# Attention scores in 64x64 tiles over 192 keys, and the sequence loop written out

## What was changed

Each score matmul becomes two, one for each half of the queries. Each uses 64 rows and 64 columns of the array; with a predecessor window it streams the 192 keys that the 64 queries can see, and in a first window 64 or 128. K is kept for all four windows of a sequence, so the key range is contiguous and one mask serves all windows. The parts of the score banks that no matmul writes now are cleared once with zeros; VectorE still reads the full width, and the mask covers them. The hardware loops over the body are written out by Python's own loop.

```diff
-        mask = sb("mask", [P, 2, 2 * P])
+        mask = sb("mask", [P, 2 * P])
...
-            kT = sb("kT", [P, IC, 2, P])
+            kT = sb("kT", [P, IC, NW, P])
...
-                with eng.Fori(0, ITER - 1) as i:
+                for i in range(ITER - 1):
                     for st in own_order(body, later):
                         one(st, i)
...
+                    pe.wait_ge(cleared, 4)
...
-                            n = 2 * P if w else P
+                            k0 = (w - 1) * P if w else 0
                             for hh in range(2):
-                                for par in range(2):
-                                    head = head_of(2 * st["g"] + par, hh)
-                                    r = slice(DH * par, DH * par + DH)
-                                    mm = pe.matmul(sc[(g + par) % 4][:, hh, 0:n], qT[r, head // 2, :],
-                                                   kT[r, head // 2, :, :].rearrange("p a b -> p (a b)")[:, 0:n],
-                                                   start=True, stop=True)
-                                    if hh == 1:
-                                        mm.then_inc(s_full, 1)
+                                for half in range(2):
+                                    a0, a1 = (half * QH, half * QH + 3 * QH) if w else (0, (half + 1) * QH)
+                                    for par in range(2):
+                                        head = head_of(2 * st["g"] + par, hh)
+                                        r = slice(DH * par, DH * par + DH)
+                                        mm = pe.matmul(sc[(g + par) % 4][half * QH:(half + 1) * QH, hh, a0:a1],
+                                                       qT[r, head // 2, half * QH:(half + 1) * QH],
+                                                       kT[r, head // 2, :, :].rearrange("p a b -> p (a b)")[:, k0 + a0:k0 + a1],
+                                                       start=True, stop=True)
+                                        if hh == 1 and half == 1:
+                                            mm.then_inc(s_full, 1)
...
-                            slots = [(w % 2, win % 4)] + ([(1 - w % 2, (win - 1) % 4)] if w else [])
+                            slots = [(1, win % 4), (0, (win - 1) % 4)] if w else [(0, win % 4)]
...
+                    for k in range(4):
+                        v.memset(sc[k], 0.0).then_inc(cleared, 1)
```

More of the change, by code:

```diff
@@ L42 @@
 MW = K + E
-N_MADE = 18
+N_MADE = 16
 L = 2
@@ L48 @@
 HID = D * 4 * 2 // 3
+QH = P // 2
 HJ = [P] * ((HID - P // 2) // P) + [(HID - P // 2) % P, P // 2]
@@ L577, in _ @@
                     pool.memset(below[:, :], 0.0).then_inc(made, 1)
-                    pool.memset(mask[:, :, :], 0.0).then_inc(made, 1)
+                    pool.memset(mask[:, :], 0.0).then_inc(made, 1)
                     pool.memset(earlier[:, :], 1.0).then_inc(made, 1)
@@ L586, in _ @@
                               ).then_inc(made, 1)
-                    pool.wait_ge(made, N_MADE - 7)
+                    pool.wait_ge(made, N_MADE - 5)
                     pool.affine_select(out=earlier[:, :], in_=earlier[:, :], compare_op=ALU.is_gt, fill=0.0,
@@ L595, in _ @@
                                        base=0, pattern=[[1, K]], channel_multiplier=-1).then_inc(made, 1)
-                    for par in range(2):
[L597 to L603, removed]
+                    cur, prev = mask[:, P:2 * P], mask[:, 0:P]
+                    pool.affine_select(out=cur, in_=cur, compare_op=ALU.is_ge, fill=MASKED, base=0,
+                                       pattern=[[-1, P]], channel_multiplier=1).then_inc(made, 1)
+                    pool.affine_select(out=prev, in_=prev, compare_op=ALU.is_ge, fill=MASKED, base=0,
+                                       pattern=[[1, P]], channel_multiplier=-1).then_inc(made, 1)
                     n = [0]
@@ L1357, in build @@
             edge = sem("edge")
+            cleared = sem("cleared")
             summed = sem("summed")
@@ L1462, in _ @@
                         one(st, 0, fetch_first=st["kind"] == "pick" and st["pick"] == 0)
-                    with sp.Fori(0, ITER - 1) as i:
+                    for i in range(ITER - 1):
                         wait_full(sp, body[0]["use"] - 1, i)
@@ L1681, in one @@
                                 o = wait_full(a, u + k, i)
-                                dst = kT[:, :, st["win"] % 2, :] if k else qT[:, :, :]
+                                dst = kT[:, :, w, :] if k else qT[:, :, :]
                                 a.copy(dst, o[:, :].rearrange("p (c t) -> p c t", c=IC)
@@ L1829, in one @@
                                     ins = v.tensor_tensor_reduce(
-                                        prob[:, g % 4, hh, 0:n], sc[g % 4][:, hh, 0:n], mask[:, w % 2, 0:n], -1.0, 3.0e38,
+                                        prob[:, g % 4, hh, 0:n], sc[g % 4][:, hh, 0:n], mask[:, 2 * P - n:2 * P], -1.0, 3.0e38,
                                         ALU.add, ALU.min, nm[:, g % 4, hh:hh + 1])
```

## What the kernel has to compute

```python
bq = q.reshape(b, h, w, WINDOW, d) * QK_SCALE
bk, bv = (look_around(bk), look_around(bv))      # the window before, then its own: 256 keys
sim = jnp.einsum('bhwid,bhwjd->bhwij', bq, bk)
mask = (i < j) | (i > j + WINDOW) | (j == -1)
sim = jnp.where(mask, -jnp.finfo(sim.dtype).max, sim)
attn = jax.nn.softmax(sim, axis=-1)
out = jnp.einsum('bhwij,bhwjd->bhwid', attn, bv)
```

## The kernel as it stood

| | before |
|---|---|
| time, median of 3 runs | 1814.92 us (1814.35 to 1815.34) |
| the profiled execution's span | 1816.9 us |
| TensorE matmuls busy | 1683.9 us (93%), 8519 instructions |
| TensorE weight loads busy | 1011.6 us (56%) |
| VectorE busy | 1078.9 us (59%) |
| ScalarE busy | 908.6 us (50%) |
| score matmuls, 256 columns | 768, busy 98.1 us, mean 392 ns |
| score matmuls, 128 columns | 256, busy 18.6 us, mean 285 ns |
| share of TensorE in the chain that ended last | 73% |

### One profiled run, no edit

The page is one execution under the profiler, slowest core; times in us unless marked ns, Lnnn a source line. Parts: engine busy times, 40 slices in busy tenths (PEclk is TensorE's granted clock), DMA queues, the critical chain, the costliest instruction groups (busy, mean ns, idle before and its releaser), DMA issues.

```text
span 1816.9 us, 28033 instructions
## 1 busy us (share of the span) xinstructions
PE 1683.9 (93%) x8519; PEld 1011.6 (56%) x8521; DVE 1078.9 (59%) x2980; ACT 908.6 (50%) x2193; POOL 171.0 (9%) x278
## 2 busy tenths in 40 slices
PE   5879997799999999899999998999999999999996
PEld 2468885455555555455555554555555555555565
DVE  7763333566666666467666665666666656566652
ACT  2213332466464646374746473647473737474731
POOL 5024432010100010000100010001000000000000
PEclk8759998799999999999999999999999999999998
DMA  7724443010000010100000101001001000000000
GB/s 232 279 61 143 128 124 102 29 48 1 27 10 1 1 61 10 37 1 16 21 1 1 53 19 37 1 5 32 1 1 47 1 24 1 1 1 1 1 24 12
DMA packets 59078, 72.31 MB, mean 40 GB/s; under 512 B 16628, under 2 KB 44872, under 8 KB 58808
## 3 DMA queue, kind: packets, MB, share of 16 engines
q1 hardware_dynamic: 50088, 58.77, 9.8%
q0 software_dynamic: 5344, 10.72, 2.4%
q10 hardware_dynamic: 3504, 1.06, 0.2%
HBM read 50.61 MB, written 19.92 MB: 39 GB/s over the span
## 4 chain that ended last, share of the span: by engine, by line
PE 73%; DVE 5%; issue 3%; ACT 3%; DMA 0%; POOL 0%; ACTq 0%; DVEq 0%; POOLq 0%
PE pj L1523 18%; PE pj L1611 17%; PE pj L1617 8%; PE pj L1589 6%; PE sp L1547 5%; PE ob L1572 5%; PE sp L1557 4%; PE pj L1531 3%; PE pj L1513 1%; PE pj L1581 1%; DVE ssum L1806 1%; DVE direct L1816 1%; PE pj L1595 1%; PE pj L1599 1%; PE pj L1623 1%
## 5 line engine op out<-in xcount | busy, mean ns | idle before, releaser
L1523 PE MATMUL pj<-wqkv,xT 128*128 128x512 f32 x768 | 348.4, 604 | 6.1 <-issue 5.5
L1611 PE MATMUL pj<-xsq,w 128*128 128x512 f32 (+3 forms) x748 | 325.2, 579 | 7.0 <-DVE hid L1890 4.5
L1692 ACT ACTIVATE prob<-prob,nm 128x256 f32<-128x256 f32 (+1 forms) x512 | 239.2, 469 | 65.9 <-DVE nm L1829 65.7
L1523 PEld LDWEIGHTS pj<-wqkv,xT 128*128 128x128 f32 x768 | 146.3, 194 | 179.7 <-issue 179.7
L1829 DVE CUSTOM_DVE_ANT_0 prob<-sp,mask 128x256 f32<-128x256 f32 (+1 forms) x512 | 167.9, 384 | 112.5 <-issue 112.5
L1611 PEld LDWEIGHTS pj<-xsq,w 128*128 128x128 f32 (+1 forms) x748 | 135.4, 191 | 137.0 <-issue 128.1
L1557 PEld LDWEIGHTS sp<-ident,prob 128*128 128x128 f32 x896 | 107.7, 142 | 91.7 <-issue 71.0
L1572 PE MATMUL ob<-pT,vv 128*64 128x128 f32 x1792 | 120.6, 280 | 28.0 <-DVE pT L1425 21.7
L1617 PE MATMUL pj<-hid,w 128*128 128x512 f32 (+3 forms) x340 | 140.5, 568 | 1.2 <-DVE hid L1890 1.2
L1557 PE MATMUL sp<-ident,prob 128*128 128x128 f32 x896 | 128.9, 276 | 12.4 <-ACT prob L1692 12.2
L1795 DVE TENSOR_TENSOR direct<-qkraw,tabs 128x1024 f32<-128x1024 f32 x64 | 78.3, 1223 | 90.9 <-ACT qkraw L1663 90.9
(11 more groups left out here) (301 smaller groups left out, 2268.5 us busy)
## 6 DMA issues: line engine op xcount, KB each, us to landing
w1x<-w_folded SPq DMA_DIRECT2D x72, 128.0 KB, 2.6
slots_y<-yt SPq DMA_DIRECT2D x36, 256.0 KB, 2.2
x1tok<-in_x_dram SPq DMA_DIRECT2D x10, 512.0 KB, 4.3
w1m<-in_L_ffn_w_dram SPq DMA_DIRECT2D x8, 512.0 KB, 6.8
w2m<-in_L_ffn_w_dram SPq DMA_DIRECT2D x8, 512.0 KB, 8.8
x_after_moe<-x1tok SPq DMA_DIRECT2D x8, 512.0 KB
x1out<-x_after_moe SPq DMA_DIRECT2D x8, 512.0 KB, 3.5
out_dram<-x1out SPq DMA_DIRECT2D x7, 512.0 KB, 2.9
```

The costliest lines, as they stand in the source:

```text
L1523: mm = pe.matmul(o[:, :], xs(s, c, w * P, P), wqkv[:, l, c, k * INNER:(k + 1) * INNER], start=(c == 0), stop=(c == DC - 1))
L1611: mm = pe.matmul(o[0:P if j == NJ - 1 else HJ[j], 0:tn], cols, h[:, c, t0:t1], start=(c == 0), stop=(c == DC - 1))
L1692: ins = a.activation(prob[:, g % 4, hh, 0:n], prob[:, g % 4, hh, 0:n], ACT.Exp, bias=nm[:, g % 4, hh:hh + 1], scale=-1.0, accum_out=rs[:, ...
```

## Measured

New time over old: 0.9939, so faster.

The kernel after takes 1803.71 us (median of 4 runs, 1802.45 to 1805.7) against 1814.63 us before in the same comparison. The ratio is 0.9939, with a 95% interval of 0.9926 to 0.9952: 11.1 us faster, between 8.7 and 13.4. The profiled execution of after spans 1803.9 us, that of before 1816.9. One execution of one kernel further down ran at a mean granted clock of 0.555, where the others had about 0.96, and took 2885.41 us; its time is left out.

The account below looks back on a forecast made before the run. The prediction took TensorE, busy for 93% of the span, to set the pace. From 1814.9 us it took 9 for scores and 11 for the loop and added 1 for setup: about 1796 us, range 1781 to 1812.

Parts of the forecast that it names:

- 9 us gained on scores: Score matmuls on TensorE: a middle between 20 us gained in 48 later windows and nearly nothing there, with first windows growing.
- 11 us on the loop: Hardware loop ends on TensorE: two stalls with slow projections after them, 2 x 5.9 us, vanish when the code runs straight on.
- four tiles running side by side: Scores of a window with a predecessor: 32 matmuls of 192 columns take 1.58 us, 0.42 us less; 20 us over 48 windows.
- a floor of about 55 ns per instruction: Score matmuls: if this is the least per instruction, later windows stay near 2.0 us and first ones lose 13.6 us in all.
- the group that the prediction named: Probabilities times V on TensorE: 16 matmuls in 1.09 us, cited as the densest packing, about 55 ns per matmul.
- First windows did not grow: Scores of the 16 first windows: they gain nothing, or grow by about 0.85 us each if the instruction floor holds.
- what its score matmuls gain or lose reaches the end almost whole: TensorE, busy for 93% of the span and repeatedly idle only in short softmax waits, passes score changes on to the total time.
- Setup: Clearing four score banks once and building two fewer masks cost or save about a microsecond; the sum counts 1 us of cost.

## Looking back

### Why the prediction was right in its direction and its range, with two terms mis-sized

**The whole.** The forecast was 1796 us, from 9 us gained on scores and 11 us on the loop. The kernel took 1803.71 us. It is faster, as forecast, but by the ratios to the kernel before both terms came out near 5 to 6 us. The main cause of the measured gain is the removal of TensorE's stalls at the two loop ends together with a small part of the faster scores: writing out the loops alone gave 5.8 us, and the tiles added about 5 us (2 to 8) to make 11.1. (The four slots of K and the single mask came with the tiles; no run has them apart.)

**Scores on TensorE: better than forecast.** The prediction took a middle between four tiles running side by side (1.58 us per window) and a floor of about 55 ns per instruction (2.0 us). The trace after shows 32 matmuls of 192 columns in 1.53 us, where 16 of 256 columns took 2.00. That is 48 ns per matmul with the pipeline's filling counted in, and the 32 matmuls of a first window take 1.10 us or 34 ns each, so there is no floor at 55 ns. The four tiles do run side by side: two at a time, at the 0.41 ns per column of the old scores, 32 matmuls of 192 columns would take 2.5 us and the group's 0.3 us of filling. (The 55 ns do not follow from the group that the prediction named, since 1.09 us for 16 matmuls is 68 ns; they are the step from that group to one of 32 matmuls in 1.97 us.) First windows did not grow: 1.10 us against 1.16 before. Over 48 and 16 windows TensorE saves 48 x 0.47 + 16 x 0.06 = 23.5 us. The Trainium skill, TensorEngine Tiling (Array Packing), section Tiling Modes, states that different tiles can load weights and multiply in parallel. The trace agrees, with 1.53 us for twice the instructions.

**The step that failed: "what its score matmuls gain or lose reaches the end almost whole".** TensorE was busy for 93% of the span with few waits, and the prediction read from this that it alone set the pace, and that only the softmax was ever waited for (15 short waits, 5.1 us in all, were for VectorE's normalised Q and K). TensorE set the pace only as long as its score groups took 2.00 us. The timelines show the limit. ScalarE in the kernel after, behind the scores that start at 614.62 us (two table loads and the gelu, then eight exponentials of which the first and last are shown, then the copy of the projections):

```profile
614.40 1.28 ACT L1729 ACT_TABLE_LOAD   x1
615.69 2.34 ACT L1729 ACTIVATE gb<-gb 128x2560 f32<-128x2560 f32 x1
617.94 0.71 ACT L1730 ACTIVATE gb<-gb,b 64x512 f32<-64x512 f32 x1
618.66 1.28 ACT L1732 ACT_TABLE_LOAD   x1
619.96 0.51 ACT L1695 ACTIVATE prob<-prob,nm 128x256 f32<-128x256 f32 x1
...
623.41 0.49 ACT L1695 ACTIVATE prob<-prob,nm 128x256 f32<-128x256 f32 x1
623.81 0.19 ACT L1695 ACTIVATION_READ_ACCUMULATOR prob<-prob,nm 128x1 f32 x1
623.90 1.04 ACT L1666 COPY qkraw<-pj 128x512 f32<-128x512 f32 x2
```

TensorE in the kernel after, over the same stretch:

```profile
614.62 1.53 PE L1549 MATMUL sp<-kT,qT 64*64 64x192 f32 x32
616.08 1.98 PE L1614 MATMUL pj<-xsq,w 128*128 128x512 f32 x4
617.90 5.31 PE L1523 MATMUL pj<-wqkv,xT 128*128 128x512 f32 x12
623.05 1.04 PE L1560 MATMUL sp<-ident,prob 128*128 128x128 f32 x8
624.61 7.11 PE L1614 MATMUL pj<-xsq,w 128*128 128x512 f32 x16 [0.53 <-ACT qkraw L1666]
```

ScalarE works without a break from 614.40 us to the copy at 623.90, and it starts this run before the scores are computed, so faster scores cannot shorten it. TensorE arrives 0.5 us earlier at the feed-forward matmuls, and waits 0.53 us for that copy to free the bank. The same place in the kernel before, first ScalarE's copy, then TensorE, which finds it done and does not wait:

```profile
624.75 1.04 ACT L1663 COPY qkraw<-pj 128x512 f32<-128x512 f32 x2
...
624.37 1.04 PE L1557 MATMUL sp<-ident,prob 128*128 128x128 f32 x8
625.46 7.10 PE L1611 MATMUL pj<-xsq,w 128*128 128x512 f32 x16
```

This comes to 7.9 us in 15 sequences. The second loss is alike: the variance matmul behind another score group waits for a 1.06 us square on ScalarE and VectorE's addition after it. Its waits grow from 2.7 us, before and with written-out loops alone, to 6.8 us. The matmul in the kernel before, and in the kernel after:

```profile
594.00 1.12 PE L1599 MATMUL pj<-xsq,mean_w 128*128 128x512 f32 x2
...
593.15 1.12 PE L1602 MATMUL pj<-xsq,mean_w 128*128 128x512 f32 x2 [0.27 <-DVE xsq L1880]
```

There is a third, in nine sequences, where the transposes of a later window wait for its exponentials. With the loops written out and scores as before, and in the kernel after:

```profile
835.47 0.66 PE L1557 MATMUL sp<-ident,prob 128*128 128x128 f32 x4 [1.13 <-ACT prob L1692]
...
833.72 0.66 PE L1560 MATMUL sp<-ident,prob 128*128 128x128 f32 x4 [1.36 <-ACT prob L1695]
```

The first two were not to be seen in these sequences in the profile before, because TensorE's slower scores just covered them. The three together account for what was lost. Successive sequences start their scores about 88 or about 93 us apart. In one of the shorter kind without a fall of the granted clock, the scores save 1.47 us of TensorE, and 0.53, 0.27 and 0.23 us of it go into longer waits; the remaining 0.44 us are close to the 0.40 us that it gained (88.18 us with the loops written out, 87.78 us in the kernel after). In one of the longer kind, without the third wait, 0.67 us remain, and it gained 0.69 (93.26 to 92.57 us).

The runs show that this is the cause. With scores in tiles rather than as before, the gain was about 5 us with the whole softmax, 12 us by the ratios (13.4 by the medians) with half of ScalarE's exponentials left out, and 19 us (22 by the medians) with half of the squares for the variance left out as well, against 23.5 us of TensorE time saved. The steps between these are uncertain by 5 to 8 us; the distances between first-window scores, in sequences without a fall of the granted clock, are not, since they repeat within 0.03 us in each trace, but for one of 88.54 us (all kernels with loops written out; us, shorter kind, then longer):

| | scores as before | scores in tiles | shorter by |
|---|---|---|---|
| whole softmax | 88.18, 93.26 | 87.78, 92.57 | 0.40, 0.69 |
| half the exponentials | 87.67, 92.96 | 86.80, 91.82 | 0.87, 1.14 |
| and half the squares | no trace at the same clock | 86.45, 91.47 | 1.22, 1.49 against scores as before in the row above |

The last row comes near the 1.47 us that the scores save, provided that the shorter squares do nothing for the old scores, which their times of 1804.2 and 1802.99 us with and without suggest. The Trainium skill, TensorEngine Tiling (Array Packing), section Performance Considerations, warns that tiling speeds up TensorE but not the engines that empty PSUM, whose copies may become the bottleneck. The trace agrees with 7.9 us of waiting for such a copy, though what delays the copy are the exponentials ahead of it.

**The loop: the mechanism was right, the size was too large.** The prediction read a stall of 2.83 us and slow projections after it, 5.9 us together, took the second loop end to cost as much, and forecast about 11 us. The second costs less: 2.68 us of idle time and 1.51 us of slower projections (6.83 against 5.32 us), 4.2 us together. Writing out the loops alone gave 5.8 us by the ratio (3.8 to 7.8; 7.6 by the medians), writing out TensorE's alone 7.4 us (5.4 to 9.6). So TensorE's own jump causes the stalls, and they do vanish: the idle time of 2.83 us ahead of the projections and their 8.36 us became no idle time and 5.32 us. The Trainium skill, Runtime: NRT & Kernel Launch, section Instruction fetch mechanics, states that a taken branch breaks the sequential prefetch of instructions and stalls until its target is fetched, where that is not at hand. The trace agrees in the two stalls of 2.83 and 2.68 us; that the time went to fetching was not shown. What takes back the rest was not settled. The trace with written-out loops has most other sequences longer by 0.04 to 0.2 us each, and two falls of the granted clock, of about 1.3 us each, one of them at a former loop end; with TensorE's loop alone written out there are four, where the trace before has one beside its loop ends.

**Setup.** Clearing four banks and building two masks fewer was put at about a microsecond of cost. The first scores start at 332.35 us in the kernel after and at 332.66 before, but among four kernels with the old setup this start lies anywhere from 330.0 to 333.6 us, so a microsecond either way cannot be seen.

**The range.** It is 31 us wide, and would have held even with all 23.5 us of the scores in the sum (1781.4 us), so that it held says little for the mechanism. The forecast came within 8 us because the term for scores was put at less than half of what TensorE gains, with a floor for one instruction as the argument, which does not exist. That was luck, a nearly right size for the wrong reason, and still 4 us too much.

### What to carry to other kernels

An engine that is 93% busy with few waits may hide another one that is only half a microsecond behind it. Before a gain on the busy engine is counted whole, follow each stretch to the next step that needs another engine, and see how long that engine has been done by then: what it has in hand is about the most that this stretch can gain, unless that engine also starts sooner. Distances between the same step in successive sequences showed this here to a few hundredths of a microsecond, where the times of whole executions spread by several. In this kernel a loop end cost a stall of the engine that jumps (2.83 and 2.68 us), and also the slower matmuls after it (3.0 and 1.5 us); the loop to write out first is that of the engine that sets the pace.

### What was not expected of the hardware

Twice the number of matmuls, each on a quarter of the array, with three quarters of the columns, took 1.53 us in place of 2.00.

TensorE's granted clock falls in some sequences and not in others with the same pauses. The timeline of TensorE in the kernel after, first a sequence without a fall, then one with it:

```profile
661.39 1.09 PE L1575 MATMUL ob<-pT,vv 128*64 128x128 f32 x16 [0.46 <-issue]
663.94 1.09 PE L1575 MATMUL ob<-pT,vv 128*64 128x128 f32 x16 [1.45 <-DVE pT L1424]
665.26 1.10 PE L1531 MATMUL pj<-ident,direct 128*128 128x128 f32 x8 [0.23 <-DVE direct L1822]
...
1022.10 1.09 PE L1575 MATMUL ob<-pT,vv 128*64 128x128 f32 x16 [0.46 <-issue]
1024.64 1.63 PE L1575 MATMUL ob<-pT,vv 128*64 128x128 f32 x16 [1.45 <-DVE pT L1424]
1026.20 1.97 PE L1531 MATMUL pj<-ident,direct 128*128 128x128 f32 x8
```

The stretches of both in the kernel after: length, busy time of TensorE, weight loads, VectorE, ScalarE and GpSimd with counts, granted clock, DMA share and GB/s:

```profile
1022.00:1033.45 11.45, 9.91 (x52) 6.12 (x52) 8.91 (x15) 3.82 (x8) 2.11 (x5) 0.85 0.13 51
661.30:671.44 10.14, 8.37 (x52) 4.77 (x53) 8.86 (x15) 3.72 (x8) 1.53 (x4) 1.00 0.12 47
```

Idle for 0.46 and 1.45 us in both, TensorE keeps the granted clock of 1.00 (2.4 GHz) in the first, and has a mean of 0.85 in the second: the same 8 transposes take 1.97 us in place of 1.10, at a granted clock of 0.50 (1.2 GHz). Such a sequence is 1.3 us longer (93.89 against 92.58 us). The trace of after has four of them, the one with written-out loops and scores as before two and that of before one besides its loop ends. They are a likely part of the spread between executions, 1802.45 to 1805.7 us for the kernel after; which sequences fall was not settled.
